# Attention in groups of two units with row-tiled scores, a group norm in two runs, and a new order of the second layer

**Profiler page.** How to read it: one execution, slowest core, us unless ns; L and a number is a source line. 1 busy time by engine, 2 the same in 40 slices (tenths; PEclk the granted TensorE clock), 3 DMA queues, 4 the chain that set the end, 5 groups by cost and what they waited for, 6 DMA issues and landing times.

```text
span 391.8 us, 4475 instructions; the slowest of 8 cores (386.4 to 391.8 us)
## 1 busy us (share of the span) xinstructions
PE 357.0 (91%) x1612; PEld 245.7 (63%) x1612; DVE 277.4 (71%) x388; ACT 168.4 (43%) x274; POOL 126.7 (32%) x125
## 2 busy tenths in 40 slices
PE   0496999999999989899999999987799999999896
PEld 0374866655655545455544567866587878887675
DVE  2795455477878889788779529589688263579875
ACT  1292333475666447555766735332044232114210
POOL 0173000015414432241003179848140220056440
PEclk9999899999999999999999999999699999999999
DMA  7938000320150202020081000500002000000023
GB/s 166 278 147 213 3 0 2 109 54 0 44 225 1 55 0 54 2 54 0 6 275 42 2 0 0 215 2 1 0 2 107 2 2 0 0 3 0 0 83 134
DMA packets 8086, 22.34 MB, mean 57 GB/s; under 512 B 1280, under 2 KB 1792, under 8 KB 7168
## 3 DMA queue, kind: packets, MB, share of 16 engines
q1 hardware_dynamic: 8064, 22.05, 18.6%
HBM read 15.76 MB, written 2.10 MB: 46 GB/s over the span
## 4 chain that ended last, share of the span: by engine, by line
PE 56%; DVE 16%; issue 13%; ACT 4%; DMA 4%; POOL 4%; SPq 0%; DVEq 0%; POOLq 0%; ACTq 0%
PE fill L396 23%; PE scores L396 12%; PE scores L448 9%; PE pv_ps L464 8%; DVE neg_max L928 4%; POOL total L1390 2%; DMA kk<-kk 2%; DMA x_in<-in_x 2%; DVE nf_line L950 2%; ACT probs L785 2%; ACT kk L743 2%; DVE vec_split L1076 1%; DVE centred_t L1067 1%; PE pv_ps L582 1%; DVE scaled L1240 1%
## 5 line engine op out<-in xcount | busy, mean ns | idle before, releaser
L785 ACT ACTIVATE probs<-scores,neg_max 128x1024 f32<-128x1024 f32 x64 | 71.5, 1118 | 83.9 <-DVE neg_max L928 83.6
L928 DVE TENSOR_REDUCE neg_max<-scores 128x1 f32<-128x1024 f32 x64 | 77.0, 1220 | 22.6 <-PE scores L448 21.8
L448 PE MATMUL scores<-qq,kk 128*128 128x512 f32 x256 | 72.6, 407 | 3.2 <-DMA kk<-kk 2.2
L448 PEld LDWEIGHTS scores<-qq,kk 128*128 128x128 f32 x256 | 45.8, 188 | 35.3 <-issue 18.2
L464 PE MATMUL pv_ps<-probs,vs 128*64 128x512 f32 x256 | 62.0, 605 | 3.3 <-POOL vs L1354 3.3
L1354 POOL TENSOR_TENSOR vs<-v_sb,inv_sum 128x128 f32<-128x128 f32 x32 | 12.8, 400 | 129.9 <-DVE inv_sum L1033 129.9
L396 PE MATMUL fill<-xn,wqk 128*128 128x512 f32 x168 | 44.4, 406 | 0.8 <-ACT xn L770 0.8
L396 PEld LDWEIGHTS fill<-xn,wqk 128*128 128x128 f32 x168 | 32.7, 196 | 9.5 <-issue 1.9
L464 PEld LDWEIGHTS pv_ps<-probs,vs 128*64 128x64 f32 x256 | 15.5, 136 | 33.3 <-issue 26.1
L396 PE MATMUL fill<-wv,xn 128*128 128x512 f32 x96 | 25.1, 414 | 1.3 <-DVE qq L906 1.3
L396 PE MATMUL scores<-wkv,t_split 128*128 128x512 f32 x96 | 25.1, 416 | 0.0
(11 more groups left out here) (177 smaller groups left out, 590.2 us busy)
## 6 DMA issues: line engine op xcount, KB each, us to landing
kk<-kk SPq DMA_DIRECT2D x16, 256.0 KB, 3.7
x_in<-in_x SPq DMA_DIRECT2D x8, 256.0 KB, 8.2
raw_qk<-in_w_qk SPq DMA_DIRECT2D x4, 512.0 KB, 13.5
wkv_raw<-in_w_kv SPq DMA_DIRECT2D x1, 2048.0 KB, 9.7
x_res<-in_x SPq DMA_DIRECT2D x4, 512.0 KB, 7.9
out<-tok SPq DMA_DIRECT2D x7, 256.0 KB, 2.3
raw_v<-in_w_v SPq DMA_DIRECT2D x1, 1024.0 KB, 10.3
raw_p<-in_w_proj SPq DMA_DIRECT2D x1, 1024.0 KB, 8.2
```

Of the source, the lines that this page charges most:

```text
L448: mm = pe.matmul(s_ps[h][:, cols(half)], kk[:, h, part, s * P:(s + 1) * P], qq[:, pair % 2, h, cols(half)], start=(part == HI), stop=(part ...
L785: nc.scalar.activation(probs[:, k % 2, h, :], s_ps[h][:, :], ACT.Exp, bias=neg_max[:, k % 2, h:h + 1], accum_out=row_sum[:, k % 2, h:h + 1 ...
L928: nc.vector.tensor_reduce(neg_max[:, k % 2, h:h + 1], s_ps[h][:, :], AX_X, ALU.max, negate=True)\
```

**Old kernel.**

- median of 3 runs: 393.17 us (393.08 to 393.8)
- profiled execution: 393.62 us; span of its slowest core 391.8 us, of the others 386.4 to 391.2
- TensorE busy: 357.0 us, 91% of the span, 1612 products
- VectorE / ScalarE / GpSimd busy: 277.4 / 168.4 / 126.7 us
- first products of scores start: 38.59 us into the span
- last projection tiles, after the last values: from 228.57 us
- wait of the first scores for the DMA copies of K: 2.2 us
- the four score products of one head in the chain, without a gap before them: 0.91 us

**Reference program.**

```python
# layer 0
xn = group_norm(x, 32 groups) * gn_w + gn_b
q, k, v = split(w_qkv @ xn + b_qkv, per head)          # 8 heads of 64
weight = softmax(einsum('bct,bcs->bts', q * s, k * s), axis=t)    # s*s = 1/8
a = einsum('bts,bcs->bct', weight, v)                  # softmax runs over the query positions t
x = x + w_proj @ a + b_proj
# layer 1, on tokens
t = T(x)
q, k, v = split(layer_norm(t) @ W_qkv.T + b_qkv);  k = softmax(k, over the tokens)
t = t + (q @ (k.T @ v) per head) @ W_out.T + b_out
w_lora = NF4_TABLE[qidx] * scales                      # 16-entry table, blocks of 64
t = t + (layer_norm(t) @ w_lora.T) @ W.T
```

**Change tried.**

- Scores: K and Q keep their high and low parts on the head's own 64 partitions. A unit is, for each half of the queries, three split terms times two heads, each a product over 64 rows; the two heads stand on different rows of the array and write different banks. The DMA copies of K go.
- Softmax: maximum and exponential are taken per half of the queries with both heads together in the maximum, and each half has its own maximum; GpSimd, ScalarE and VectorE join the two halves with small operations into two factors on the values.
- Order: units are taken two at a time (scores, filling tile, scores, values of the previous group's second unit, values of this group's first). Three buffers of probabilities instead of two. NF4 lines start at unit 2 instead of 5. The first value tile moves behind the first scores.
- Start: the image and the weights of Q and K come in contiguous blocks; the group norm runs for chunks 0 and 1 first, then for 2 and 3, with the first products interleaved.
- Layer 1: separate buffers for the centred tokens of the two halves, other places for means, variances and rows among the products, the low parts of the key and value weights made by VectorE instead of GpSimd, and their sums by GpSimd instead of VectorE.

```diff
...
 FIRST, SECOND, WHOLE = (0, 1), (2, 3), (0, 1, 2, 3)
-PROLOGUE = QK_ORDER[:4] + [("V", 0)]
+DUOS = UNITS // 2
...
+    0: ([("V", 0)], [("V", 1)]),
+    1: ([("V", 2), ("Q", 1, 0)], [("V", 3)]),
+    2: ([("V", 4), ("Q", 1, 1)], [("V", 5)]),
+    3: ([("V", 6), ("K", 1, 0)], [("V", 7)]),
...
+for _n, _tile in enumerate(QK_ORDER[7:]):
+    FILL[4 + _n] = ([_tile], [])
+FILL[13] = ([("W", 0), ("W", 1)], [])
+EARLY_H = {14: [(0, (0, 1))], 15: [(0, (2,)), (1, (0, 1))]}
...
+        probs = [place(f"probs{n}", at, [P, 2, L]) for n, at in enumerate((144, 152, 208))]
...
-            def copy_k(pair, half):
-                sp.wait_ge(evacuated["QK"], tile_count(("K", pair, half))[1])
-                c = cols(half)
-                sp.dma_start(kk[64:128, 0, :, c].bitcast(F32), kk[0:64, 0, :, c].bitcast(F32)).then_inc(k_copied[half], 16)
-                sp.dma_start(kk[0:64, 1, :, c].bitcast(F32), kk[64:128, 1, :, c].bitcast(F32)).then_inc(k_copied[half], 16)
...
+            for i in range(2):
+                sp.dma_start(x_in[:, i, :], x[i, :, :]).then_inc(x_loaded[i], 16)
...
+            sp.dma_start(x_in[:, 2, :], x[2, :, :]).then_inc(x_loaded[2], 16)
+            sp.dma_start(raw_qk[:, 0, :, :], w_qk[0, :, :, :]).then_inc(qk_loaded[0], 16)
+            sp.dma_start(x_in[:, 3, :], x[3, :, :]).then_inc(x_loaded[3], 16)
...
-            def scores(k, h):
+            def scores(k):
                 pair, s = k // SC, k % SC
-                if s == 0 and h == 0:
-                    pe.wait_ge(evacuated["QK"], tile_count(("Q", pair, 1))[1])
-                if s % 4 == 0 and h == 0:
-                    pe.wait_ge(k_copied[s // 4], 32 * (pair + 1))
-                if k > 0:
-                    pe.wait_ge(exp_done[h], k)
+                if s % 4 == 0 and k > 0:
+                    pe.wait_ge(evacuated["QK"], max(tile_count(("Q", pair, 1))[1], tile_count(("K", pair, s // 4))[1]))
                 for half in range(2):
-                    for part in (HI, LO):
-                        mm = pe.matmul(s_ps[h][:, cols(half)], kk[:, h, part, s * P:(s + 1) * P], qq[:, pair % 2, h, cols(half)],
-                                       start=(part == HI), stop=(part == LO))
-                mm.then_inc(scores_ready[h], 1)
+                    if k == 0:
+                        pe.wait_ge(evacuated["QK"], tile_count(("Q", 0, half))[1])
+                    if k > 0:
+                        pe.wait_ge(exp_done[half], 2 * k)
+                    for n, (a, m) in enumerate(SPLITS):
+                        for h in range(2):
+                            rows = slice(HD * h, HD * (h + 1))
+                            mm = pe.matmul(s_ps[half][:, cols(h)], kk[rows, pair % 2, a, s * P:(s + 1) * P],
+                                           qq[rows, pair % 2, m, cols(half)], start=(n == 0), stop=(n == len(SPLITS) - 1))
+                    mm.then_inc(scores_ready[half], 1)
             def values(k):
                 pair, s = k // SC, k % SC
-                pe.wait_ge(vs_ready, k + 1)
                 for half in range(2):
-                    if k == 0:
-                        pe.wait_ge(evacuated["QK"], 4)
-                    elif s == 0:
-                        pe.wait_ge(a_raw, 2 * (pair - 1) + half + 1)
+                    bank = pv_banks(pair)[half]
+                    if s == 0:
+                        pe.wait_ge(*left_bank(bank_user_before(("PV", pair, half))))
+                    pe.wait_ge(vs_ready, 2 * k + half + 1)
                     for h in range(2):
-                        mm = pe.matmul(pv_ps[64 * h:64 * h + 64, cols(half)], vs[:, k % 2, h * HD:(h + 1) * HD],
-                                       probs[:, k % 2, h, cols(half)], start=(s == 0), stop=(s == SC - 1))
+                        mm = pe.matmul(tile_ps[bank][64 * h:64 * h + 64, :], vs[:, k % 2, half, h * HD:(h + 1) * HD],
+                                       probs[k % DEEP][:, h, cols(half)], start=(s == 0), stop=(s == SC - 1))
...
+            prologue(three, 0, 0)
+            prologue(three[:1], 0, 1)
+            group_means(1)
+            prologue(three, 1, 0)
+            prologue(three[:1], 1, 1)
+            group_spreads(1)
+            for c in range(2):
+                prologue(three[1:], c, 1)
...
+            for duo in range(DUOS):
+                first, second = FILL.get(duo, ([], []))
+                scores(2 * duo)
+                for t in first:
+                    if t == ("V", 0):
+                        fill_tile(t, WHOLE, (0, 1))
+                        fill_tile(t, WHOLE, (2,))
+                    else:
+                        fill_tile(t, WHOLE)
+                for j, chunks in EARLY_H.get(duo, ()):
+                    projection(j, chunks)
+                scores(2 * duo + 1)
+                for t in second:
+                    fill_tile(t, WHOLE)
+                if duo > 0:
+                    values(2 * duo - 1)
+                values(2 * duo)
...
             early = range(CH - 1)
-            projection(0, [2])
-            projection(1, early)
+            projection(1, [2])
+            projection(2, early)
             values(UNITS - 1)
-            projection(2, early)
...
-                ffn_out(j, FIRST)
-                if j == 1:
-                    mean(3)
-                elif j == 5:
-                    rstd_to_rows(3)
-                ffn_out(j, SECOND)
+                ffn_out(j, early)
+                if j == 4:
+                    variance(3)
+                ffn_out(j, [CH - 1])
                 if j == 0:
                     variance(2)
                 elif j == 1:
+                    mean(3)
+                elif j == 2:
                     rstd_to_rows(2)
-                elif j == 3:
-                    variance(3)
+                elif j == 5:
+                    rstd_to_rows(3)
...
+                add = bias0[:, BK, pair:pair + 1] if kind == "K" else bq_scaled[:, pair:pair + 1]
+                nc.scalar.activation(qk_side[kind][:, pair % 2, HI, cols(half)], ps, ACT.Identity, bias=add).then_inc(qk_tile_hi, 1)
...
+            def exponentials(k, half, h):
+                act.wait_ge(max_ready[half], k + 1)
+                if k >= DEEP:
+                    act.wait_ge(pv_done, k - DEEP + 1)
+                at = k % DEEP
+                nc.scalar.activation(probs[at][:, h, cols(half)], s_ps[half][:, cols(h)], ACT.Exp, bias=neg_max[:, at, half, h:h + 1],
+                                     accum_out=row_sum[:, at, half, h:h + 1]).then_inc(exp_done[half], 1)
+            def half_weights(k):
+                act.wait_ge(shift_ready, k + 1)
+                at = k % DEEP
+                nc.scalar.activation(half_weight[:, at, :, :], max_shift[:, at, :, :], ACT.Exp).then_inc(weight_ready, 1)
             for k in range(UNITS):
-                for h in range(2):
-                    act.wait_ge(max_ready[h], k + 1)
-                    if k >= 2:
-                        act.wait_ge(pv_done, k - 1)
-                    nc.scalar.activation(probs[:, k % 2, h, :], s_ps[h][:, :], ACT.Exp, bias=neg_max[:, k % 2, h:h + 1],
-                                         accum_out=row_sum[:, k % 2, h:h + 1]).then_inc(exp_done[h], 1)
-                    if h == 1 and k % SC == 0 and k > 0:
-                        attention_hi(k // SC - 1)
-                    for t in finished(k, h):
-                        if t[0] in "QK":
-                            qk_tile(t)
+                exponentials(k, 0, 0)
+                exponentials(k, 0, 1)
+                exponentials(k, 1, 0)
+                exponentials(k, 1, 1)
+                half_weights(k)
...
-                for h in range(2):
-                    rows, other = slice(64 * h, 64 * h + 64), slice(64 - 64 * h, 128 - 64 * h)
-                    if kind == "K":
-                        hi, dst, add = kk[rows, h, HI, cols(half)], kk[rows, h, LO, cols(half)], bias0[rows, BK, pair:pair + 1]
-                    else:
-                        hi, dst = qq[rows, pair % 2, h, cols(half)], qq[other, pair % 2, h, cols(half)]
-                        add = bq_scaled[rows, pair:pair + 1]
-                    ins = nc.vector.scalar_tensor_tensor(out=dst, in0=ps[rows, :], scalar=add, in1=hi.bitcast(F32),
-                                                         op0=ALU.add, op1=ALU.subtract)
-                ins.then_inc(evacuated["QK"], 1)
+                ps = tile_ps[BANK[t]]
+                side = qk_side[kind]
+                add = bias0[:, BK, pair:pair + 1] if kind == "K" else bq_scaled[:, pair:pair + 1]
+                nc.vector.scalar_tensor_tensor(out=side[:, pair % 2, LO, cols(half)], in0=ps, scalar=add,
+                                               in1=side[:, pair % 2, HI, cols(half)].bitcast(F32), op0=ALU.add, op1=ALU.subtract)\
+                    .then_inc(evacuated["QK"], 1)
...
-            def maximum(k, h):
-                dve.wait_ge(scores_ready[h], k + 1)
```

(125 more changed lines are left out.)

534 lines of the change are left out of this document (292 added, 242 removed).

**Estimate beforehand.** The prediction took TensorE to bound the kernel where the change acts: 15 - 3 + 5 + 4 - 1 = 20 us, 393 - 20 = 373 us, lowered to 371 us for the early start; range 358 to 384 us.

**After the run.** The edit saved 7.8% of the run time.

The changed kernel takes 362.94 us, the kernel before 393.49 us in the same job: the ratio is 0.9216, with a 95% interval of 0.919 to 0.9243, so 7.8% faster. The forecast was 371 us (358 to 384). One of the changed kernel's four executions ran slow (407.33 us, with one die's granted clock at 0.82 to 0.85) and is left out of the ratio. The slowest core's span is 360.8 us instead of 391.8 us, 31.0 us less.

The account below looks back on a forecast made before the run.

Parts of the forecast that it names:

- the main term: Attention scores: two heads' products side by side, six steps taking 1.37 us instead of 1.83 a unit; 15 us saved.
- The rival that the prediction named: Attention scores: row tiles do not overlap, twelve products cost 2.74 us, 29 us more, about 414 us; slower overall given 0.09.
- The softmax's chain: Attention's last groups: score, maximum, exponential, value chain grows in steps with few products to hide it; 3 us off the gain.
- The start: Before the first scores: products begin after half the image, no K copies; 8 us earlier, 3 us given back, 5 us gained.
- the term for layer 1: Second layer's waits for the diagonal, 6.2 us: separate buffers and the new order should return about 4 us.
- the 1 us: Second layer: VectorE's four weight pieces ahead of the last attention piece may cost 1 us.
- the 2 us that were added without a term of their own: Whole kernel: the early start may give somewhat more than its 5 us, so 371 us instead of 373.

**Why the prediction was right, and where it was too small.**

**The direction and the main term were right.** The prediction said that two heads' score products on different rows would run side by side, twelve in six steps, and save 0.46 us a unit (two heads times 128 keys; there are 32), 15 us in all. The chain has 1.59 us a unit instead of 2.05 us: 0.46 x 32 = 14.7 us. Both are 0.22 us above the 1.37 and 1.83 us of the forecast, which had left out what a change between groups of different shapes costs; that it is the same on both sides is luck. This is the main cause of the measured gain of 30.6 us. With both heads' products put on the same rows the changed kernel took 401.0 us instead of 362.9 us, so the overlap alone is worth 38.1 us to it: without it the twelve products are slower than the eight of before, and the change would have lost 2%. The rival that the prediction named, no overlap, was priced at 29 us of longer scores and a time of about 414 us. In that run a unit's scores took 2.98 us, 0.93 us more than before, 30 us over 32 units; its time is 401 us and not 414, as the other parts gained more than the prediction gave them and the longer scores cover the 1.7 us that TensorE waits for exponentials in the changed kernel.

The Trainium skill's page "TensorEngine Tiling (Array Packing)", in Key Properties, says that tiles operate independently and can execute matmuls in parallel. By that rule the trace agrees: with the heads' products in turn in the program, the scores of a unit still took 1.60 us.

**The softmax's chain cost slightly more than was allowed for it.** Three us were taken off for the last units, which have few other products to hide the softmax behind. In the changed kernel their three groups of two units take 28.7 us (175.80 to 204.54 us). Their products alone would take 3 x (2 x 1.59 + 3.58) = 20.3 us and about 4.3 us for the nineteen others (at 0.228 us), 24.6 us in all: 4.1 us are lost there, 1.7 us of them as waits for the exponentials. In the kernel before the same six units take 25.8 us (197.92 to 223.69 us), where 6 x (2.05 + 1.87) and eight others at 0.228 us make 25.3 us: 0.4 us lost. So the new softmax costs 3.7 us there.

**The other products of the attention stage were passed over.** The stage gained 14.1 us at equal work, where 15 - 3 = 12 us were forecast. Added up from each product's start to the next one's, the scores went from 69.3 to 53.4 us with their waits, the value products from 61.2 to 59.2, the tiles of Q, K and V from 57.2 to 58.5, and the rest, mainly the projection, from 7.3 to 9.6. The tiles rose although one of them had 1.5 us of slow clock in the kernel before (next paragraph): between groups of other shapes each of the twenty takes about 0.15 us more.

**The start was sized too small.** Eight us earlier were forecast, less 3 us of work moved behind, 5 in all. The first scores came 10.0 us earlier (28.6 us instead of 38.6), 7.1 us without the value tile of 2.9 us that moved behind them. With the first run of the norm made to wait for nearly the whole image the kernel took 367.2 us, 4.3 us more. The rest is in the traces alone: the waits ahead of the first scores, 1.3 us and 2.2 us (for the DMA copies of K), are gone. The low clock behind them is gone as well (granted 0.85 from 38.5 to 50 us, so a part of it at 1.2 GHz, and 2.4 GHz up to there); it made the next tile 1.5 us longer and counts in the attention stage. So what the missing copies are worth by themselves is not shown, nor what the loading in contiguous blocks is.

**The step that failed is the term for layer 1, in size and in cause.** Layer 1's norms pass through two diagonal matrices that VectorE makes and TensorE waits for. The prediction gave 4 us to the separate buffers and the new order, from the 6.2 us of these waits, and took 1 us off for VectorE's extra work: 3 us. Layer 1, with the end of the projection ahead of it, gained 8.1 + 1.6 = 9.7 us at equal work (up to its context matrices, and behind them). Putting the order and the buffers back cost only 2.8 us (365.8 us). Moving the weights' low parts back to GpSimd changed nothing (362.7 us), so the 1 us was not there either. The larger part is a piece of the change that the prediction passed over: GpSimd's instructions of 2048 columns were cut into four. In the kernel before, VectorE's cast of four columns took 4.5 us, until GpSimd's 4.98 us instruction ended; TensorE waited 5.0 us for the diagonal behind it, and its next twelve products took 4.64 us instead of 2.7 us (granted clock 0.64 between 278 and 284 us, mostly the lower level of 1.2 GHz). With the pieces alone the kernel before took 386.6 us instead of 392.7 us, 6.1 us less, and its layer 1 was 6.3 us shorter in the trace. If the two parts add up, 6.3 + 2.8 = 9.1 of the 9.7 us are explained; both together were not run apart from the rest of the change.

The Trainium skill's page "SBUF — State Buffer", in the section "SBUF: two separate sides", says that VectorE and GpSimd share a port pair under an exclusive lock, held for the whole instruction, so that the other fully blocks; on VectorE's side it names instructions in a two-port mode and those with two inputs in SBUF. By that rule the trace agrees for this cast, which ended 0.02 us behind GpSimd's instruction, and for the maximum ahead of it, which took 3.67 us instead of 0.69 and ended 0.56 us behind GpSimd's instruction before; the scalar_tensor_tensor ahead of these, one of whose inputs lies in PSUM, kept its 0.75 us beside GpSimd's instruction. Ahead of the prediction the 5.0 us wait was read as a matter of order; the row of the cast, 4.5 us for four columns, would have named its cause.

**The sum.** The forecast of 371 us (20 us, and some for an early start) missed 362.9 by 8 us inside its range: about 6.7 us of it in layer 1, 2 us at the start, 2 us in the attention stage, less the 2 us that were added without a term of their own; the 0.7 us over are rounding and the difference between times and spans.

**What to carry to other kernels.**

Two products with half the contraction each, on different rows of the array and into different banks, cost what one costs (0.23 us a pair here): count row-tiled work in pairs, add about 0.2 us for each change between products over 64 and over 128 rows, and test it by putting both on the same rows, not by changing their order. When one small instruction of VectorE takes microseconds, look at what GpSimd runs at that moment, and cut GpSimd's long instructions near a latency chain into pieces. A long wait of TensorE can cost more than its own length: behind the 5.0 us the clock fell, and the next twelve products took 1.9 us more, so it became about 7; behind the 1.2 and 0.48 us that were left with the pieces the granted clock stayed at 1.00.

**What the runs showed of the hardware that was not expected.**

A product on free rows starts ahead of products that precede it in the program: with three products of one head before three of the other, the first of each still started within 0.025 us, and the unit took 1.60 us as in alternating order. The Trainium skill's page "TensorE: Matmul & The Clock Gate", Part 3, "The mechanism", says that matmuls keep strict program order in start and end; the starts in this trace differ from that for two row tiles. Products that follow each other on the same 64 rows are no shorter than products over all 128 rows: with both heads' products on the same rows they start 0.232 us apart within a group, and those over 128 rows 0.227 us. A change between the two kinds costs about 0.2 us: the step to it and the step behind it are 0.31 to 0.34 us each, and so twelve of either kind take 2.94 to 2.98 us there.
